# A state-space scan over two states at once, with the carry added in PSUM

## The edit

One scan instruction now covers two neighbouring states, 1024 columns in two neighbouring PSUM banks. The first decay column of every slot of `da` is set to zero once and is no longer written, so the recurrence begins anew at each state. In chunks 1 to 3 the carried term, decay of column 0 times the last state, is worked out for all 16 states of a tile in small instructions of GpSimd and ScalarE, split into two bfloat16 parts, and added to column 0 of the PSUM bank by two one-column products of TensorE. VectorE waits for both decays and both banks; TensorE refills both banks at the odd step; ScalarE refills each slot as before, but both are freed by the same scan.

```diff
--- before.py
+++ after.py
@@ -124,6 +124,8 @@
         tails = sb("tails", [128, 48], F32)
         hcol = sb("hcol", [128, 256], F32)
         pa = sb("pa", [128, 256], F32)
+        cx = sb("cx", [128, 32], F32)
+        cb = sb("cb", [128, 64], BF16)
         bct = sb("bct", [128, 128], BF16)
         ident = sb("ident_sb", [128, 128], BF16)
         wcol = sb("wcol", [128, 64], F32)
@@ -136,7 +138,7 @@
         cone = sb("cone", [128, 2], F32)
         st = sb("st", [128, 64], F32)
 
-        psX = [pt(f"psX{i}", [128, CH], F32) for i in range(NX)]
+        psX = [pt(f"psX{i}", [128, 2 * CH], F32) for i in range(NX // 2)]
         psY = pt("psY", [128, CH], F32)
         psG = [pt(f"psG{i}", [128, CH], F32) for i in range(3)]
 
@@ -171,6 +173,7 @@
         po_dt = sig("po_dt")
         po_tail = sig("po_tail")
         po_ln = sig("po_ln")
+        po_cy = sig("po_cy")
 
         ac_set = sig("ac_set")
         ac_ln = sig("ac_ln")
@@ -179,6 +182,7 @@
         ac_da = sig("ac_da")
         ac_silu = sig("ac_silu")
         ac_carry = sig("ac_carry")
+        ac_d0 = sig("ac_d0")
 
         v_set = sig("v_set")
         v_ln = sig("v_ln")
@@ -446,8 +450,29 @@
                 e.wait_ge(pe_g.sem, pe_g.of("wt", n - 2))
             e.wait_ge(ac_silu.sem, ac_silu.of(c, it))
             e.wait_ge(po_dt.sem, po_dt.of("dt", n))
+            if c > 0:
+                if n - 2 >= NT:
+                    e.wait_ge(po_cy.sem, po_cy.of("lo", n - 2))
+                e.tensor_scalar(cx[:, p * 16:p * 16 + 16], pa[:, it * 16:it * 16 + 16], d[:, 0:1], 1.0,
+                                ALU.mult, ALU.mult).then_inc(po_cy.sem, po_cy.up("t", n))
             e.tensor_tensor(wv[:, p * CH:(p + 1) * CH], d, uslot(c, it), ALU.mult).then_inc(
                 po_dt.sem, po_dt.up("w", n))
+
+        def pool_carry(e, n):
+
+            c, it = n // 16, n % 16
+            x = cx[:, n % 2 * 16:n % 2 * 16 + 16]
+            b = n % 2 * 32
+            h = hcol[:, it * 16:it * 16 + 16]
+            e.wait_ge(ac_d0.sem, ac_d0.of(n))
+            e.wait_ge(ac_carry.sem, ac_carry.of(G(c - 1, it, 15)))
+            if n - 2 >= NT:
+                e.wait_ge(pe_x.sem, pe_x.of(G(0, n - 2, 15)))
+            e.tensor_tensor(cb[:, b:b + 16], x, h, ALU.mult).then_inc(po_cy.sem, po_cy.up("hi", n))
+            e.tensor_tensor(x, x, h, ALU.mult).then_inc(po_cy.sem, po_cy.up("x", n))
+            e.wait_ge(po_cy.sem, po_cy.of("x", n))
+            e.tensor_tensor(cb[:, b + 16:b + 32], x, cb[:, b:b + 16], ALU.subtract).then_inc(
+                po_cy.sem, po_cy.up("lo", n))
 
         def pool_conv(e, c, j):
 
@@ -544,6 +569,8 @@
         def pool_between(e, c, it, s):
             n = c * NT + it
             g = G(c, it, s)
+            if s == (8 if it < 15 else 10) and NT <= n + 1 < NC * NT:
+                pool_carry(e, n + 1)
             if it < 15 and s == 6:
                 pool_dtw(e, n + 1)
             if it == 15 and s == 7 and c < LASTC:
@@ -736,14 +763,22 @@
             p = n % 2
             if g >= NX:
                 e.wait_ge(v_ss.sem, v_ss.of("scan", g - NX))
+            o = g % 2 * CH
+            ps = psX[g // 2 % (NX // 2)][:, o:o + CH]
             if s == 0:
                 e.wait_ge(ac_g.sem, ac_g.of("wt", n))
             if it == 0:
                 e.wait_ge(po_dg.sem, po_dg.of(c, s))
             for q in range(4):
-                mm = e.matmul(psX[g % NX][:, q * 128:(q + 1) * 128],
+                mm = e.matmul(ps[:, q * 128:(q + 1) * 128],
                               wT[:, p * CH + q * 128:p * CH + (q + 1) * 128],
-                              diagB[:, s * CH + q * 128:s * CH + (q + 1) * 128], start=(q == 0), stop=(q == 3))
+                              diagB[:, s * CH + q * 128:s * CH + (q + 1) * 128], start=(q == 0), stop=(q == 3 and c == 0))
+            if c > 0:
+                if s == 0:
+                    e.wait_ge(po_cy.sem, po_cy.of("lo", n))
+                for i in (0, 16):
+                    mm = e.matmul(ps[:, 0:1], ident[:], cb[:, p * 32 + i + s:p * 32 + i + s + 1],
+                                  start=False, stop=(i == 16))
             mm.then_inc(pe_x.sem, pe_x.up(g))
 
         def pe_ysum(e, g):
@@ -877,7 +912,8 @@
                 pe_dbu(e, g)
             for g in range(NG):
                 e.wait_ge(v_ss.sem, v_ss.of("scan", g))
-                if g + NX < NG:
+                if g % 2 == 1 and g + NX - 1 < NG:
+                    pe_dbu(e, g + NX - 1)
                     pe_dbu(e, g + NX)
                 if g >= LAG and (g - LAG) % GW == 0:
                     for i in range(GW):
@@ -1009,6 +1045,11 @@
             e.wait_ge(ac_sp.sem, ac_sp.of("e", n))
             e.activation(sp[:, 0:CH], sp[:, 0:CH], AF.Ln, bias=cone[:, 0:1]).then_inc(ac_sp.sem, ac_sp.up("l", n))
 
+        def ac_d0exp(e, n):
+            x = cx[:, n % 2 * 16:n % 2 * 16 + 16]
+            e.wait_ge(po_cy.sem, po_cy.of("t", n))
+            e.activation(x, x, AF.Exp).then_inc(ac_d0.sem, ac_d0.up(n))
+
         def ac_decay(e, g):
             c, it, s = cis(g)
             n = g // 16
@@ -1018,7 +1059,7 @@
                 e.wait_ge(po_dt.sem, po_dt.of("dt", n))
             b = (g % NDA) * CH
             p = n % 2
-            e.activation(da[:, b:b + CH], dtt[:, p * CH:(p + 1) * CH], AF.Exp,
+            e.activation(da[:, b + 1:b + CH], dtt[:, p * CH + 1:(p + 1) * CH], AF.Exp,
                          scale=pa[:, it * 16 + s:it * 16 + s + 1]).then_inc(ac_da.sem, ac_da.up(g))
 
         def ac_out(e, c, lt, n2):
@@ -1081,6 +1122,8 @@
                 ac_softplus(e, n + 1)
             if it == 15 and s == 5 and c < LASTC:
                 ac_softplus(e, n + 1)
+            if s == (7 if it < 15 else 9) and NT <= n + 1 < NC * NT:
+                ac_d0exp(e, n + 1)
             if it < 15 and s == 10:
                 ac_wt(e, n + 1)
             if it == 15 and s == 11 and c < LASTC:
@@ -1225,19 +1268,16 @@
         def v_scan(e, g):
             c, it, s = cis(g)
             q = g % NHL
-            e.wait_ge(ac_da.sem, ac_da.of(g))
-            e.wait_ge(pe_x.sem, pe_x.of(g))
+            e.wait_ge(ac_da.sem, ac_da.of(g + 1))
+            e.wait_ge(pe_x.sem, pe_x.of(g + 1))
             if g >= NHL and g % GW == 0:
                 w = (g - NHL) // GW
                 e.wait_ge(v_cm.sem, v_cm.of(w))
             if g >= NHL and (g - NHL) % 4 == 0 and (g - NHL) // 256 < LASTC:
                 e.wait_ge(ac_carry.sem, ac_carry.of(g - NHL + 3))
-            if c > 0 and s % 4 == 0:
-                e.wait_ge(ac_carry.sem, ac_carry.of(G(c - 1, it, s + 3)))
             b = (g % NDA) * CH
-            init = 0.0 if c == 0 else hcol[:, it * 16 + s:it * 16 + s + 1]
-            e.tensor_tensor_scan(hl[:, q * CH:(q + 1) * CH], da[:, b:b + CH], psX[g % NX][:, 0:CH], init,
-                                 ALU.mult, ALU.add).then_inc(v_ss.sem, v_ss.up("scan", g))
+            e.tensor_tensor_scan(hl[:, q * CH:(q + 2) * CH], da[:, b:b + 2 * CH], psX[g // 2 % (NX // 2)][:, 0:2 * CH], 0.0,
+                                 ALU.mult, ALU.add).then_inc(v_ss.sem, v_ss.up("scan", g) + v_ss.up("scan", g + 1))
 
         def v_prod(e, w):
 
@@ -1369,8 +1409,12 @@
             e.tensor_scalar(idx[:, 0:8], rowid, idx[:, 9:10], None, ALU.add).then_inc(v_set.sem, v_set.up("rows"))
             e.wait_ge(v_set.sem, v_set.n)
             e.tensor_copy(offs[:, 0:9], idx[:, 0:9]).then_inc(v_set.sem, v_set.up("offs"))
+            for b in range(NDA):
+                e.memset(da[:, b * CH:b * CH + 1], 0.0).then_inc(v_set.sem, v_set.up("da", b))
+            e.wait_ge(v_set.sem, v_set.n)
             for g in range(NG):
-                v_scan(e, g)
+                if g % 2 == 0:
+                    v_scan(e, g)
                 v_between(e, *cis(g))
             v_prod(e, NG // GW - 1)
             v_gate(e, NC * NT - 1)
```

## The computation

```python
def step(prev_x, inp):
    delta_t, B_t, u_t = inp
    dA = jnp.exp(jnp.einsum('bi,is->bis', delta_t, A))
    dB_u = jnp.einsum('bi,bs,bi->bis', delta_t, B_t, u_t)
    x_t = dA * prev_x + dB_u
    return (x_t, x_t)
y = jnp.einsum('lbis,lbs->lbi', states, C_T) + u_T * D
```

## The kernel as it stood

| what | value |
|---|---|
| time, median of 3 runs | 1868.61 us (1868.34 to 1870.58) |
| profiled execution, its own time | 1869.91 us |
| span of the slowest core in the trace | 1868.3 us |
| VectorE (DVE) busy | 1712.9 us, 92% |
| TensorE (PE) busy | 1372.8 us, 73% |
| ScalarE (ACT) busy | 1355.3 us, 73% |
| GpSimd (POOL) busy | 994.1 us, 53% |
| VectorE busy from 1000 to 1200 us | 195.36 us |
| scans with a carried start | 768, mean 1258 ns |
| scans from zero | 256, mean 1201 ns |

### Profiler output for the unedited kernel

The page is one execution under the profiler, slowest core; times in us unless marked ns, Lnnn a source line. Parts: engine busy times, 40 slices in busy tenths (PEclk is TensorE's granted clock), DMA queues, the critical chain, the costliest instruction groups (busy, mean ns, idle before and its releaser), DMA issues.

```text
span 1868.3 us, 34638 instructions; the slowest of 8 cores (1860.8 to 1868.3 us)
## 1 busy us (share of the span) xinstructions
PE 1372.8 (73%) x9057; PEld 733.9 (39%) x9057; DVE 1712.9 (92%) x1615; ACT 1355.3 (73%) x2401; POOL 994.1 (53%) x903
## 2 busy tenths in 40 slices
PE   6777687777777777677877777777876766666665
PEld 2343444334443434344444434343443433333322
DVE  6568999999999999999999999999999999999963
ACT  6488699997688887888678888878675655565522
POOL 2322488884558677774466686776253232342113
PEclk9898789998988989889979899889988878787788
DMA  9546455665433433443433334432421111011101
GB/s 162 94 78 118 74 90 96 103 110 110 83 63 60 81 71 63 82 85 81 82 63 68 72 63 79 84 74 46 91 55 24 37 29 46 15 43 26 52 1 45
DMA packets 93069, 130.78 MB, mean 70 GB/s; under 512 B 33108, under 2 KB 55892, under 8 KB 92884
## 3 DMA queue, kind: packets, MB, share of 16 engines
q0 software_dynamic: 34992, 73.84, 26.4%
q1 hardware_dynamic: 57892, 54.73, 10.0%
HBM read 179.30 MB, written 23.07 MB: 108 GB/s over the span
## 4 chain that ended last, share of the span: by engine, by line
DVE 32%; PE 25%; issue 20%; ACT 16%; POOL 4%; DMA 1%; DVEq 1%; ACTq 0%; POOLq 0%; SPq 0%
DVE hl L1239 21%; ACT da L1021 8%; DVE hm L1251 5%; PE psY L759 5%; PE psX L744 4%; PE psG L649 3%; PE psG L662 3%; PE psG L689 3%; DVE st L1189 3%; PE psG L727 3%; ACT L1021 2%; POOL cacc L464 1%; DVE mb L1221 1%; DVE ygs L1264 1%; PE psG L713 1%
## 5 line engine op out<-in xcount | busy, mean ns | idle before, releaser
L1021 ACT ACTIVATE da<-dtt,pa 128x512 f32<-128x512 f32 x1024 | 724.9, 723 | 331.7 <-DVE hl L1239 329.1
L1239 DVE TENSOR_TENSOR_SCAN hl<-da,hcol,psX 128x512 bf16<-128x512 f32 x768 | 920.9, 1258 | 3.1 <-PE psX L744 1.3
L744 PE MATMUL psX<-diagB,wT 128*128 128x128 bf16 x4096 | 413.9, 234 | 381.6 <-DVE hl L1239 370.2
L744 PEld LDWEIGHTS psX<-diagB,wT 128*128 128x128 bf16 x4096 | 298.5, 104 | 573.3 <-issue 496.8
L1251 DVE TENSOR_TENSOR hm<-hl,crep 128x2048 bf16<-128x2048 bf16 x256 | 348.6, 1362 | 0.2 <-PE psY L759 0.2
L1239 DVE TENSOR_TENSOR_SCAN hl<-da,psX 128x512 bf16<-128x512 f32 x256 | 293.4, 1201 | 50.4 <-PE psX L744 30.8
L759 PE MATMUL psY<-hm,ident_sb 128*128 128x512 bf16 x1024 | 320.3, 443 | 0.6 <-DVE hl L1239 0.6
L649 PE MATMUL psG<-hT,win 128*128 128x512 bf16 x896 | 243.9, 421 | 5.3 <-DMA win<-w_in 4.1
L444 POOL TENSOR_TENSOR dtt<-dtt,sp 128x512 f32<-128x512 f32 x64 | 81.8, 1278 | 280.9 <-ACT sp L1010 280.4
L464 POOL TENSOR_TENSOR cacc<-cacc,lnb 128x512 f32<-128x512 f32 x144 | 208.2, 1446 | 21.7 <-POOL lnb L461 0.4
L461 POOL TENSOR_SCALAR lnb<-craw,wcol 128x512 f32<-128x512 f32 x144 | 135.8, 943 | 81.3 <-ACT tails L928 64.1
(11 more groups left out here) (138 smaller groups left out, 1660.3 us busy)
## 6 DMA issues: line engine op xcount, KB each, us to landing
win<-w_in POOLq DMA_DIRECT2D x112, 256.0 KB, 5.6
wdt<-w_dt POOLq DMA_DIRECT2D x64, 256.0 KB, 5.5
wxr<-w_x POOLq DMA_DIRECT2D x28, 512.0 KB, 6.3
xr<-x SPq DMA_DIRECT2D x20, 512.0 KB, 5.8
d_sz<-zst SPq DMA_DIRECT2D x64, 128.0 KB, 2.7
szl<-d_sz SPq DMA_DIRECT2D x64, 128.0 KB, 4.1
y<-fb SPq DMA_DIRECT2D x14, 512.0 KB, 3.5
d_yg<-ygs SPq DMA_DIRECT2D x48, 128.0 KB, 2.1
```

The source lines that it names most:

```text
L744: mm = e.matmul(psX[g % NX][:, q * 128:(q + 1) * 128], wT[:, p * CH + q * 128:p * CH + (q + 1) * 128], diagB[:, s * CH + q * 128:s * CH + ...
L1021: e.activation(da[:, b:b + CH], dtt[:, p * CH:(p + 1) * CH], AF.Exp, scale=pa[:, it * 16 + s:it * 16 + s + 1]).then_inc(ac_da.sem, ac_da.u ...
L1239: e.tensor_tensor_scan(hl[:, q * CH:(q + 1) * CH], da[:, b:b + CH], psX[g % NX][:, 0:CH], init, ALU.mult, ALU.add).then_inc(v_ss.sem, v_ss ...
```

## Measured

Change in run time: +4.4%.

The changed kernel takes 1954.18 us (median) against 1869.23 us before: a ratio of 1.0441 with a 95% interval of 1.04 to 1.0482. It is slower by 85 us.

A forecast was written before the change was run, and what follows sets the result against it. The prediction took VectorE, mostly its series of scans, to bound the kernel. From 1868 us it took off 74 for the long scans and added 110 for the coarser hand-over: about 1905 us, range 1845 to 1965 us.

The forecast's parts named there:

- VectorE bounds the kernel, and its waits were small: On VectorE, where the change acts: busy 92% of the span, waits for TensorE and ScalarE only 32.2 and 19.4 us.
- The long scan saves about 74 us, all on the path: On VectorE, scan pairs fall from 2.36 to 2.19 us with a carry, 2.26 to 2.19 without: about 74 us off.
- The coarser hand-over costs about 110 us: Decays and psX banks handed over in twos, lead one scan shorter: 160 us of waits, two thirds taken, 110 us.
- The carry is small work on engines which have room: Two one-column products per state on TensorE, small work on GpSimd and ScalarE, which have room; no time added to the sum.
- The sum: Whole kernel: 1868 - 74 + 110, about 1905 us, slower; chance of slower 0.70.
- The strongest way to the other side: Remaining lead of one pair covers most blocks, which then cost only 20 us: about 1815 us; chance of faster 0.25.

## Afterwards

### Why the forecast had the direction and less than half the size

The main cause, outright: the change frees and awaits decays and PSUM banks two at a time, while ScalarE and TensorE keep an order of work in which other blocks stand between the two halves of a pair. With both decays and both bank refills moved ahead of that other work the changed kernel took 1879.09 us instead of 1954.18, 75 of the 85 us lost. The same hand-over put on the old single scans cost 118 us by itself (1870.67 to 1988.66 us), and 23 us (1870.25 to 1892.96) when both halves came first.

- **VectorE bounds the kernel, and its waits were small.** Right. VectorE was busy 92% of the span before. When 159 us of idle time came in, the time followed: 159 less the 75 us saved is the 84 us by which the span grew.
- **The long scan saves about 74 us, all on the path.** Right in work, a little high in time. Busy time fell by 75 us (1712.9 to 1638.3), and the pitch of a pair was 2.18 us where 2.19 was estimated. The 1.07 us taken for 512 further columns had no row behind it; the pitches give 1.05 (2.18 less the 1.13 of a single scan from zero). In the time the saving was 67 us in the order of the change (1988.66 us with the pair hand-over on single scans, 1922.06 with long scans and no carry) and 51.5 us with both halves first (1892.96 to 1841.46). A faster VectorE meets engines with less lead, and part of its gain becomes waiting. The Trainium skill (VectorE: DVE Perf Modes, the section on the TRN2 errata) says that a fixed latency is paid once per instruction, so that one large tile pays it once and many small ones each time. The traces agree in kind: 512 columns from zero took 1196 ns in the median and 1024 took 2281, not 2392.
- **The coarser hand-over costs about 110 us.** Right in kind and near in size: 118 us when it was put alone on the kernel before. The places named for it show in the trace: ScalarE's block for a gate tile (two table loads and two activations) between two decays, with 2.40 us of idle VectorE (1.9 forecast), and psY and psG products ahead of a refill, with 1.95 us (1 forecast). By parts it was less near. The forecast put some 82 us of waits on ScalarE's blocks and 80 on TensorE's, 160 in all; with the hand-over alone the scans' waits grew by 53 us for decays and 75 us for psX, 128 in all. The cut from 160 to 110 us was a guess at overlap, so that the total came within 8 us of 118 is in part luck. The forecast named both a lead shorter by one scan and the blocks between the halves of a pair; the runs tell them apart: 96 of the 118 us went when both halves came first, and 23 stayed.
- **The carry is small work on engines which have room.** This is the step that failed. It was priced at nothing, and costs 32 us in the order of the change (1922.06 us without the carry, 1954.18 with it) and 38 us with both halves first (1841.46 and 1879.09). Room on an engine's average says nothing of its order: ScalarE, 69% busy, stood 38.2 us in 16 waits for the small `cx` instruction of GpSimd, up to 4.7 us each, with the next decays behind it. The scans' waits that ended with a decay grew by 32 us with the carry (89.7 to 121.7), and those that ended with psX did not grow (80.8 to 76.3). So TensorE, with 1536 added one-column products and 33 us more busy time (1371.5 to 1404.8), added nothing to the scans' waits that shows there; no run left out TensorE's part alone. With both halves first the added waits of VectorE stand elsewhere: 21 us for the copy `mb`, which stands in ScalarE's line too, 12 us for psY products and 8 us for decays.
- **The sum.** 1868 - 74 + 110 is 1904, put at about 1905 us; the runs give 1870.7 - 66.6 + 118.0 + 32.1 = 1954.2. Of the 50 us between the two sums 32 are the carry, 8 the hand-over, 7 the saving, and 3 the kernel before, which took 1868.61 us at first and 1870.67 us beside these runs. The forecast of slower, and the range to 1965 us, held; the size of the change was 36 us in it and 85 on the chip.
- **The strongest way to the other side**, that the lead of one pair covers most blocks, at about 1815 us, did not happen. With both halves first the changed kernel took 1879.09 us, still not faster than before, and only without its carry, each chunk started from zero states, did it take 1841.46 us.

### What to carry to other kernels

When two steps of a pipeline are merged into one, reorder every engine that feeds them with it: all halves of the merged step first, then the work that used to stand between them. Here that gave back 75 of the 85 us lost. Count the lead in time at each place where a long block stands, and compare it with what the consumer has in hand there: in this kernel a product and a scan, 3.3 us, against a block of 5 us with its decays; the average share of an engine hides this. Price small helper instructions by where they stand in line and by whom they wait for, not by their own 0.2 us. And when a row names one of several things waited for, look up when the others ended: two of the waits shown here were put down to psX and ended with a decay.

### What was not expected of the hardware

GpSimd's 16-column products of the carry (for `cb` and `cx`) take 0.22 us mostly, and up to 1.3 us when VectorE's `hm` product runs beside them. In the timeline of the change with both halves first:

```profile
797.38 0.22 POOL L471 TENSOR_TENSOR cb<-cx,hcol 128x16 bf16<-128x16 f32 x1
797.47 1.21 DVE L1292 TENSOR_TENSOR hm<-hl,crep 128x2048 bf16<-128x2048 bf16 x1
797.56 1.20 POOL L472 TENSOR_TENSOR cx<-cx,hcol 128x16 f32<-128x16 f32 x1
...
798.90 0.22 POOL L474 TENSOR_TENSOR cb<-cx,cb 128x16 bf16<-128x16 f32 x1
```

The one in the middle ends within 0.1 us of `hm`, as in the changed kernel at 840.17 us. Of the 144 such products in the changed kernel 23 took 0.7 us or more, and each of them overlapped an `hm` product and ended 0.07 to 0.08 us after it. It is as if the two engines took turns at something; no run isolated it. It makes the chain of three small products 1 us longer where it happens, one more way in which small work is not small.
